# Shared network with stationary weight chunks and 512 moving tokens, without activation transposes

## The chip, the cores and the metric

The kernel runs on one core of one Trainium2 chip. The metric is the time of one execution in microseconds (us) of the device. Before the change three runs took 955.05, 955.87 and 956.75 us; their median is 955.87.

## The reference, cut to what matters

Input x has 4 x 512 tokens of 512 numbers, so 2,048 rows, here 16 tiles of 128 rows. All numbers are 32-bit floats.

```
x1 = x + 0.6 * sigmoid(si + sj + b) + 0.4 * layernorm(x)      # si, sj: ctx times two vectors of 128
h  = layernorm(x1)
shared = silu(h @ G.T) * (h @ U.T) @ D.T                      # 1408 hidden columns
shared = shared * sigmoid(h @ vec.T)
prob   = softmax(h @ gate_w.T)                                # 16 experts; the best 4, normed to sum 1
sparse = sum over the 4 experts e of a token: weight_e * (silu(h @ G_e.T) * (h @ U_e.T)) @ D_e.T    # 352 hidden
out = x1 + shared + sparse
```

## The kernel before, in words

The kernel is written by hand for the five engines: each has its own program, and semaphores order them. Nothing plans the order; it is what stands in each engine's program.

**Numbers.** A product of two 32-bit numbers is made from three TensorE matmuls (`three`, L958 to L962). Each operand is split into a high part, a copy rounded to TensorE's fp32r type, and a low part, the rest: high x high, high x low, low x high are summed in PSUM. ScalarE writes the high parts (a copy), VectorE the low ones (a subtraction). So weights pass from DRAM into `stage`, are split into `weights` (two buffers of high and low), and activations are split too.

**Units.** The 1,408 hidden columns of the shared network are cut into four units of 352, which have the shape of an expert. The work is then a list of steps, one for each pair of a unit and a tile of 128 tokens: 4 x 16 shared steps, then 72 steps of the experts (in this run), whose tiles are 128 gathered tokens of one expert.

**A step on TensorE** (`step`, L1007). `down` of the step before last (L993): the activations, transposed, are the stationary operand in three chunks of 128, 128 and 96 rows, the weights of 512 columns move: 9 matmuls into a PSUM bank `ps_y`. Then, in unit 0 and with the experts, `transpose_h` (L964): four transposes of the next tile's normalized rows into `ps_ht`. Then `up_or_gate` (L976) for the gate: the tile's transposed tokens `ht_hi`, `ht_lo` are stationary (four chunks of 128 of the 512 numbers), the weights of 352 columns move, 12 matmuls into `ps_g`. In unit 0 these are 370 columns, as 18 columns of the router and of the shared gate vector ride along. Then `transpose_act` (L985): three transposes of the product of the step before, `act_buf`, into `ps_at`. Then `up_or_gate` for up, 12 matmuls into `ps_u`.

**The other engines in a step.** ScalarE splits the high part of the transposed tokens (`ht_high`, L380) and of the transposed activations (`at_high`, L391), and makes silu from `ps_g` (`silu`, L396). VectorE subtracts for the low parts (`at_low`, `ht_low`), multiplies silu with `ps_u` (`product`, L618) and adds `ps_y` to the accumulator `acc` (`accumulate`, L628; in the first unit ScalarE copies instead, `keep_first`). At the start of a unit the weights of the next one are split (`split_hi` L370, `split_lo` L597): four chunks of gate and up, three of down. The split of unit 0 has its subtractions on GpSimd (L1116 to L1120).

**The start.** x is loaded in four groups of four tiles. VectorE makes the statistics (`x_stats`), Newton's steps for the inverse root (`norm_chain`, L568, small dependent operations) and coefficients; ScalarE makes tanh from `sj` and scales x; VectorE adds both (`x1_stats`, L553) and takes statistics of x1; after the second chain ScalarE writes the normalized rows into `hn_ring` (`h_rows`, L361), and TensorE transposes them. Tiles 0 to 3 come first; from tile 6 on the work is done a few steps ahead, in the steps of unit 0.

**Tokens.** In unit 0 GpSimd adds the two parts of the transposed tokens again (`keep_ht`, L1122) and SP stores them to `h_transposed` in DRAM (16 stores); in units 1 to 3 SP loads them back (`load_ht`, 48 loads), and they are split again.

**Routing.** VectorE's small operations on the logits are cut into parts and put behind steps 17 to 44 (`ROUTING`, L900). From them GpSimd writes 64 indirect transfers of slots (L1136), loads the slot table back, and gathers the normalized rows of each expert tile from DRAM (`gather`, L1149). Results of the experts are scaled by ScalarE and added to the output by GpSimd's indirect transfers (`scatter`, L1168); the shared rows are added by sixteen transfers (`add_shared`).

Of the kernel before, what the change touches and what calls it, by code (L numbers as in the profile page):

```python
# [22 lines left out]
UNITS_SHARED = 4  # L23
UNITS = UNITS_SHARED + E
EPS = 1e-5
MIX = 0.6


DOWN = [(c, min(P, I - c)) for c in range(0, I, P)]
GU_W, DN_W = 2 * I, H  # L30
LOGITS = E + 2
GU_ROOM = GU_W + LOGITS
UNIT_W = KC * GU_ROOM + len(DOWN) * DN_W
BUF_W = 2 * UNIT_W

CHUNKS = [(k * GU_ROOM, GU_W, P) for k in range(KC)]
CHUNKS += [(KC * GU_ROOM + c * DN_W, DN_W, rows) for c, (_, rows) in enumerate(DOWN)]
NCH = len(CHUNKS)
GU_CHUNKS, DN_CHUNKS = range(KC), range(KC, NCH)

SHARED_TILES = UNITS_SHARED * TILES

# [5 lines left out]
SENT = 4  # L48
NEWTON = 3
GUESS = float(0x5F3759DF)  # L50
GROUP = 4
GROUPS = TILES // GROUP
AHEAD = 6
SPLIT_FIRST = 12
COUNTS_STEP = 24
SLOT_COLS = SLOT_TILES + 2


def chunk(n, j):

    off, width, rows = CHUNKS[j]
    return off, width + (LOGITS if isinstance(n, int) and n == 0 and j < KC else 0), rows


def build(nc, x, ctx_t, w_ij, bias, gate_t, gu, dn, out):
    h_dram = nc.dram_tensor("h_rows", [TOKENS + P, H], F32, kind="Internal").ap()
    ht_dram = nc.dram_tensor("h_transposed", [TOKENS, H], F32, kind="Internal").ap()
# [3 lines left out]
    with ExitStack() as ctx:  # L71
        def sb(name, shape, dt):
            return ctx.enter_context(nc.sbuf_tensor(name, shape, dt))
# [4 lines left out]

        ident = sb("ident", [P, P], F32)
        stage = sb("stage", [P, NCH, GU_ROOM], F32)  # L80
        acc = sb("acc", [P, TILES * H], F32)
        h_ring = sb("h_ring", [P, 2, H], F32)
        ht_hi = sb("ht_hi", [P, 2, H], F32R)
        ht_lo = sb("ht_lo", [P, 2, H], F32R)
        ht_ring = sb("ht_ring", [P, 2, H], F32)
        act_buf = sb("act_buf", [P, len(DOWN) * P], F32)
        at_hi = sb("at_hi", [P, len(DOWN) * P], F32R)
        at_lo = sb("at_lo", [P, len(DOWN) * P], F32R)
# [4 lines left out]
        y_ring = sb("y_ring", [P, 2, H], F32)  # L93

# [3 lines left out]

        logits = sb("logits", [P, TILES, LOGITS], F32)
        prob = sb("prob", [P, TILES, E + SENT], F32)  # L100
        rest = sb("rest", [P, TILES, E + SENT], F32)
        top8 = sb("top8", [P, TILES, 8], F32)
        red = sb("red", [P, 4, TILES], F32)
        zneg = sb("zneg", [P, TILES], F32)
        mask = sb("mask", [P, TILES, E], F32)
        cw = sb("cw", [P, TILES, E], F32)
        count = sb("count", [P, 2, TILES, E], F32)
        before = sb("before", [P, TILES, E], F32)
        nth = sb("nth", [P, TILES, E], F32)
        work = sb("work", [P, SLOT_COLS * E], F32)  # L110
# [16 lines left out]


        ctx_sb = sb("ctx_sb", [P, TOKENS], F32)
        sj = sb("sj", [P, B * S], F32)  # L130
        si = sb("si", [P, TILES], F32)
        w_ij_sb = sb("w_ij_sb", [P, 2], F32)
        wj_rep = sb("wj_rep", [P, P], F32)
        bias_sb = sb("bias_sb", [P, 1], F32)
        hn_ring = sb("hn_ring", [P, GROUP, H], F32)
        tanh_ring = sb("tanh_ring", [P, 2, H], F32)
        zeros = sb("zeros", [P, H], F32)
        stats = sb("stats", [P, GROUP, 6], F32)

        mv = sb("mv", [P, 2, TILES + GROUP, 2], F32)  # L140
        rstd = sb("rstd", [P, 2, TILES + GROUP], F32)
        newton = sb("newton", [P, 2, 2, TILES + GROUP], F32)
        mr = sb("mr", [P, TILES], F32)
        coef = sb("coef", [P, 2, TILES], F32)
# [6 lines left out]
        ps_ht = [bank("ps_ht0"), bank("ps_ht1")]  # L151
        ps_g, ps_u = bank("ps_g"), bank("ps_u")
        ps_y = [bank("ps_y0"), bank("ps_y1")]
        ps_at, ps_r = bank("ps_at"), bank("ps_r")

        ps_si = [ps_r, ps_at, ps_g, ps_u]


        small_in, ctx_in = sem("small_in"), [sem("ctx_in0"), sem("ctx_in1")]
        x_in = [sem(f"x_in{g}") for g in range(GROUPS)]  # L160
        x1_out = [sem(f"x1_out{g}") for g in range(GROUPS)]
        hn_out = [sem(f"hn_out{q}") for q in range(GROUP)]
        pad_out = sem("pad_out")
        h_in = [sem("h_in0"), sem("h_in1")]
        gathered = [sem("gathered0"), sem("gathered1")]
        stage_in = [sem(f"stage_in{j}") for j in range(NCH)]
        slots_init, slots_out, slots_in = sem("slots_init"), sem("slots_out"), sem("slots_in")
        shared_out, scattered = sem("shared_out"), sem("scattered")

        consts, idents, passed, si_done = sem("consts"), sem("idents"), sem("passed"), sem("si_done")  # L170
        wj_ready, router_in, sj_done, sj_ready, si_ready = (
            sem("wj_ready"), sem("router_in"), sem("sj_done"), sem("sj_ready"), sem("si_ready"))

        tanh_ready, scaled_x, x1_done, h_ready = sem("tanh_ready"), sem("scaled_x"), sem("x1_done"), sem("h_ready")
        coefs_ready, chains_done = sem("coefs_ready"), sem("chains_done")
# [3 lines left out]
        ht_kept, ht_out = sem("ht_kept"), [sem("ht_out0"), sem("ht_out1")]  # L179
# [7 lines left out]
            sem("dve_step"), sem("exps_wanted"), sem("exps_done"), sem("counts_done"))  # L187
        mask_ready, slots_ready, walk_ready = sem("mask_ready"), sem("slots_ready"), sem("walk_ready")
        gather_row_ready, scatter_row_ready = sem("gather_row_ready"), sem("scatter_row_ready")

        block = ctx.enter_context(nc.Block())

        def alone(eng):


            eng.sem_inc(passed, 1)
# [61 lines left out]
        def _(sp):  # L258
# [48 lines left out]
            for t in range(GROUP):  # L307
                store_x1(t)
# [937 lines left out]
```

## Time and profile before

| what | value |
|---|---|
| median of three runs | 955.87 us (955.05 to 956.75) |
| span of the profiled execution | 953.2 us |
| TensorE, weight loads, VectorE, ScalarE, GpSimd busy | 96%, 89%, 49%, 40%, 36% of the span |
| first gate matmul | 34.95 us after the span's start |
| first down projection of an expert tile | 462.08 us |

The span goes from the first to the last instruction of one execution that the hardware profiler took; no time of its own outside the span is listed for it, and the median of the runs is 2.7 us longer. "Busy" of TensorE counts pipelined matmuls that overlap. An instruction's duration in a timeline is therefore longer than the distance to the next start; that distance is what a stream of matmuls costs. "Idle before" is what the engine waited for, and the name behind the arrow is what ended the wait.

### The profile page before, as it was taken

The numbers are of one execution on the slowest core, as the hardware profiler recorded it, in microseconds if no ns is written. First come the engines' busy times: TensorE is split into PE (matmuls) and PEld (weight loads), VectorE is DVE, ScalarE is ACT, GpSimd is POOL, SyncE is SP. The second block draws the span as 40 slices with busy tenths as digits, with TensorE's granted clock in tenths as the row PEclk, the third lists the DMA queues.
The fourth block names the chain that finished last, engine by engine and source line by source line (L and its number), as shares of the span: only waits on it lengthen the run. The fifth ranks groups of instructions, "written<-read, shape, count | busy, mean of one in ns | idle before, by whom it ended". The sixth has DMA issues, their size and how long they took to land.

```text
span 953.2 us, 21706 instructions
## 1 busy us (share of the span) xinstructions
PE 917.9 (96%) x5296; PEld 848.5 (89%) x5297; DVE 468.7 (49%) x957; ACT 382.7 (40%) x695; POOL 338.7 (36%) x413
## 2 busy tenths in 40 slices
PE   5599999999999999999999999999999999999994
PEld 4589899999999999999999999999999999999993
DVE  6876545556765655444544244443344334444221
ACT  5555455322422233222454345454445444554331
POOL 3321210000007775213344444444444444444442
PEclk9999999999999999999999999999999999999998
DMA  8543242311111154644775576764676566674443
GB/s 327 195 169 115 108 159 60 114 41 44 45 35 44 45 147 125 111 81 87 161 176 121 124 168 168 168 165 85 164 169 164 97 155 173 161 175 77 78 77 45
DMA packets 57535, 117.31 MB, mean 123 GB/s; under 512 B 9440, under 2 KB 9472, under 8 KB 57504
## 3 DMA queue, kind: packets, MB, share of 16 engines
q0 software_dynamic: 20896, 43.24, 25.7%
q1 hardware_dynamic: 35024, 70.57, 22.9%
q10 hardware_dynamic: 1584, 3.15, 0.9%
q8 instruction: 12, 0.20, 0.1%
q14 instruction: 19, 0.16, 0.0%
HBM read 80.60 MB, written 36.33 MB: 123 GB/s over the span
## 4 chain that ended last, share of the span: by engine, by line
PE 92%; DVE 4%; DMA 2%; issue 1%; ACT 1%; SPq 0%; POOL 0%; POOLq 0%; ACTq 0%; DVEq 0%
PE ps_y L960 10%; PE ps_y L961 10%; PE ps_y L962 10%; PE ps_g L960 9%; PE ps_g L962 9%; PE ps_g L961 9%; PE ps_u L960 9%; PE ps_u L961 9%; PE ps_u L962 9%; PE ps_at L990 5%; PE ps_ht L973 4%; DMA acc<-in_x 1%; DVE stats L537 1%; DVE acc L559 1%; DVE rstd L581 1%
## 5 line engine op out<-in xcount | busy, mean ns | idle before, releaser
L615 DVE TENSOR_TENSOR at_lo<-ps_at,at_hi 128x384 fp32r<-128x384 f32 x136 | 75.9, 558 | 344.8 <-ACT at_hi L394 344.2
L960 PE MATMUL ps_u<-weights,ht_hi 128*128 (+1 forms) x544 | 187.4, 344 | 0.0
L960 PE MATMUL ps_g<-weights,ht_hi 128*128 (+2 forms) x544 | 184.8, 340 | 1.4 <-DVE act_buf L621 0.7
L1176 POOL DMA_INDIRECT out_rows<-y_ring,scatter_row x72 | 114.3, 1587 | 200.3 <-ACT y_ring L413 128.2
L961 PE MATMUL ps_g<-weights,ht_hi 128*128 (+2 forms) x544 | 177.3, 326 | 0.0
L962 PE MATMUL ps_g<-weights,ht_lo 128*128 (+2 forms) x544 | 177.2, 326 | 0.0
L961 PE MATMUL ps_u<-weights,ht_hi 128*128 (+1 forms) x544 | 176.1, 324 | 0.0
L962 PE MATMUL ps_u<-weights,ht_lo 128*128 (+1 forms) x544 | 176.0, 323 | 0.0
L960 PE MATMUL ps_y<-weights,at_hi 128*128 (+3 forms) x408 | 162.1, 397 | 2.4 <-DVE at_lo L615 1.9
L961 PE MATMUL ps_y<-weights,at_hi 128*128 (+3 forms) x408 | 161.0, 395 | 0.0
L962 PE MATMUL ps_y<-weights,at_lo 128*128 (+3 forms) x408 | 159.9, 392 | 0.0
L394 ACT ACTIVATE at_hi<-ps_at 128x384 fp32r<-128x384 f32 x135 | 66.4, 492 | 229.8 <-PE ps_at L990 229.4
L1137 POOL DMA_INDIRECT slot_rows<-payload,slot_i x64 | 66.7, 1043 | 170.2 <-DVE slot_i L782 147.3
L413 ACT ACTIVATE y_ring<-ps_y,scatter_row 128x512 f32<-128x512 f32 x72 | 49.6, 690 | 170.9 <-PE ps_y L962 100.3
L1159 POOL DMA_INDIRECT h_ring<-h_rows,gather_row x74 | 83.5, 1128 | 68.7 <-POOL gather_row L1155 61.9
L960 PEld LDWEIGHTS ps_g<-weights,ht_hi 128*128 128x128 f32 x544 | 102.9, 189 | 4.3 <-DVE ht_lo L611 1.9
L961 PEld LDWEIGHTS ps_g<-weights,ht_hi 128*128 128x128 f32 x544 | 103.4, 190 | 2.3
L603 DVE TENSOR_TENSOR weights<-stage,weights 128x704 f32 (+5 forms) x133 | 102.0, 813 | 2.2 <-ACT weights L377 0.5
L962 PEld LDWEIGHTS ps_g<-weights,ht_lo 128*128 128x128 f32 x544 | 102.8, 189 | 0.0
L961 PEld LDWEIGHTS ps_u<-weights,ht_hi 128*128 128x128 f32 x544 | 102.8, 189 | 0.0
L960 PEld LDWEIGHTS ps_u<-weights,ht_hi 128*128 128x128 f32 x544 | 102.6, 189 | 0.0
L962 PEld LDWEIGHTS ps_u<-weights,ht_lo 128*128 128x128 f32 x544 | 102.4, 188 | 0.0
(156 smaller groups left out, 1237.5 us busy)
## 6 DMA issues: line engine op xcount, KB each, us to landing
stage<-in_gu SPq DMA_DIRECT2D x80, 352.0 KB, 4.9
h_ring<-h_transposed SPq DMA_DIRECT2D x48, 256.0 KB, 2.7
stage<-in_dn SPq DMA_DIRECT2D x40, 256.0 KB, 4.3
out_rows<-acc SPq DMA_DIRECT2D x16, 256.0 KB, 2.3
h_rows<-hn_ring SPq DMA_DIRECT2D x16, 256.0 KB, 2.0
h_transposed<-ht_ring SPq DMA_DIRECT2D x16, 256.0 KB, 2.3
out_rows<-acc POOLq DMA_DIRECT2D x16, 256.0 KB, 4.1
stage<-in_dn SPq DMA_DIRECT2D x20, 192.0 KB, 4.3
```

The costliest lines, as they stand in the source:

```text
L394: nc.scalar.activation(at_hi[:, :], ps_at[:, 0:len(DOWN) * P], ACT.Copy).then_inc(athi_done, 1)
L413: nc.scalar.activation(y_ring[:, b, :], ps_y[b][:, :], ACT.Copy, scale=scatter_row[:, b, 1:2].bitcast(F32)).then_inc(y_ready, 1)
L603: v.tensor_tensor(weights[0:rows, bass.ds(base + UNIT_W + off, width)], stage[0:rows, j, 0:width], weights[0:rows, bass.ds(base + off, wid ...
L615: v.tensor_tensor(at_lo[:, :], ps_at[:, 0:len(DOWN) * P], at_hi[:, :], ALU.subtract).then_inc(atlo_done, 1)
L960: pe.matmul(dst, lhs_hi, rhs_hi, start=start, stop=False)
L961: pe.matmul(dst, lhs_hi, rhs_lo, start=False, stop=False)
L962: return pe.matmul(dst, lhs_lo, rhs_hi, start=False, stop=stop)
L973: ins = pe.transpose(ps_ht[b % 2][:, k * P:(k + 1) * P], rows[:, k * P:(k + 1) * P], ident[:, :])
L990: ins = pe.transpose(ps_at[:, cs], act_buf[:, cs], ident[:, :])
L1137: pool.indirect_dma_start(slots_dram, bass.IndirectOffsetOnAxis(ap=slot_i[:, n:n + 1], axis=0), payload[:, n, :], None, bounds_check=SLOT_ ...
L1159: pool.indirect_dma_start(h_ring[:, b, :], None, h_dram, bass.IndirectOffsetOnAxis(ap=gather_row[:, b:b + 1], axis=0), bounds_check=TOKENS ...
L1176: pool.indirect_dma_start(out, bass.IndirectOffsetOnAxis(ap=scatter_row[:, b, 0:1], axis=0), y_ring[:, b, :], None, bounds_check=TOKENS + ...
```

## The change

The shared network is no longer cut into steps of the experts' shape. Its 1,408 hidden columns are 11 chunks of 128, its tokens four groups of 512. For a chunk and a group (a `q` of `SEQ`, 44 in all) the weights' 128 columns are the stationary operand, and the 512 transposed tokens of the group move: 12 matmuls for the gate, 12 for up. The result has the hidden columns on partitions, so silu times up is already what the down projection needs as its stationary operand; the transposes of the activations fall away. Down: for each of the four tiles three matmuls of 512 columns into one of four banks. The banks gather over the chunks of a block (3, 3, 3 and 2 chunks); then they are added to `acc`.

The transposed tokens of all four groups stay on chip, split (`sht_hi`, `sht_lo`). The experts' buffers lie on the place of the first groups, so their gathers wait for the 40th chunk. The router no longer rides along: after a group's tokens are split, 32 matmuls take tokens as stationary and both parts of the router's weights (36 columns) as moving operand. Normalizing goes by groups: in unit 0 VectorE and ScalarE prepare the next group's x1 at the group's first chunk, its rows at the second, its transposes at the third. The split of unit 0's weights goes from GpSimd to VectorE, in two parts (256 columns first). Routing is done in 14 of the chunks. x is loaded in single tiles for the first group. The expert steps keep their order; only their buffers and semaphores are renamed.

```diff
+BLOCKS = ((0, 1, 2), (3, 4, 5), (6, 7, 8), (9, 10))
+SEQ = [(u, g, c) for u, chunks in enumerate(BLOCKS) for g in range(GROUPS) for c in range(len(chunks))]
...
+            def silu(q):
+                act.wait_ge(gate_done, q + 1)
+                at_least(act, alo_done, q)
+                a.activation(sil[:, :], ps_g[:, :], ACT.Silu).then_inc(silu_done, 1)
+
+            def a_high(q):
+                act.wait_ge(prod_done, q + 1)
+                at_least(act, down_done, (q - 1) * GROUP)
+                a.activation(a_hi[:, q % 2, :], sil[:, :], ACT.Copy).then_inc(ahi_done, 1)
...
+            for q, (u, g, c) in enumerate(SEQ):
+                following = tiles_of(g + 1) if u == 0 and g + 1 < GROUPS else ()
+                if c == 0:
+                    for t in following:
+                        tanh_tile(t)
+                silu(q)
+                if c == 0:
+                    for t in following:
+                        scale_x(t)
+                if c == 2:
+                    for t in following:
+                        sht_high(t)
+                a_high(q)
+                if c == 0 and (u, g) > (0, 0) and (u, g) <= (1, 0):
+                    keep_first((g - 1) % GROUPS)
+                if c == 1:
+                    for t in following:
+                        h_rows(t)
+                next_unit(q)
...
+            for q, (u, g, c) in enumerate(SEQ):
+                n = g + 1 if u == 0 and g + 1 < GROUPS else None
+                if c == 1 and u > 0 and (u, g) > (1, 0):
+                    accumulate(*((u, g - 1) if g else (u - 1, GROUPS - 1)))
+                product(q)
+                if n is not None and c == 0:
+                    x1_stats(n * GROUP)
+                    x1_stats(n * GROUP + 1)
+                    a_low(q)
+                    x1_stats(n * GROUP + 2)
+                    then(x1_stats(n * GROUP + 3))
+                    moments(1, n)
+                    h_coefs(n)
+                elif n is not None and c == 2:
+                    for t in tiles_of(n):
+                        sht_low(t)
+                    a_low(q)
+                    if n + 1 < GROUPS:
+                        x_moments(n + 1)
+                        inverse_root(0, n + 1)
+                        x_coefs(n + 1)
+                    keep_logits(n)
+                else:
+                    a_low(q)
+                next_unit(q)
+                for part in ROUTING.get(q, ()):
+                    part()
...
+            def transpose_norm(t):
+                wait_h(pe, t)
+                at_least(pe, htlo_done, t - 1)
+                at_least(pe, logits_kept, t // GROUP)
+                transpose_rows(hn_ring[:, t % GROUP, :], ps_t[t % 2]).then_inc(ht_done, 1)
+
+            def route(g):
+
+                pe.wait_ge(htlo_done, (g + 1) * GROUP)
+                pe.wait_ge(wr_ready, 1)
+                for i in range(GROUP):
+                    cols = slice(i * P, (i + 1) * P)
+                    for k in range(KC):
+                        for half in (sht_hi, sht_lo):
+                            ins = pe.matmul(ps_r[:, i * 2 * LOGITS:(i + 1) * 2 * LOGITS], half[:, g, k, cols], wr[:, k, :],
...
+                    at = base + k * GU_ROOM + c * 2 * P + side * P
+                    ins = three(dst[:, :], weights[:, at:at + P], weights[:, at + UNIT_W:at + UNIT_W + P],
+                                sht_hi[:, g, k, :], sht_lo[:, g, k, :], k == 0, k == KC - 1)
...
+                    cs = slice(i * P, (i + 1) * P)
+                    ins = three(ps_y[i][:, :], a_hi[:, q % 2, cs], a_lo[:, q % 2, cs], weights[:, at:at + DN_W],
+                                weights[:, at + UNIT_W:at + UNIT_W + DN_W], c == 0, last)
...
+            for q, (u, g, c) in enumerate(SEQ):
+                if u == 0 and g > 0 and c == 0:
+                    route(g)
...
+                at_least(pe, silu_done, q)
+                gate_or_up(q, 0, ps_g).then_inc(gate_done, 1)
+                at_least(pe, prod_done, q)
+                gate_or_up(q, 1, ps_u).then_inc(up_done, 1)
+                if u == 0 and c == 2 and g + 1 < GROUPS:
+                    for t in tiles_of(g + 1):
+                        transpose_norm(t)
...
+                if q:
+                    down(q - 1)
```

## Rows read from the trace of the kernel before

**Rows 1.** The page: busy time of each engine, and the chain that ended last.

```profile
PE 917.9 (96%) x5296; PEld 848.5 (89%) x5297; DVE 468.7 (49%) x957; ACT 382.7 (40%) x695; POOL 338.7 (36%) x413
...
PE 92%; DVE 4%; DMA 2%; issue 1%; ACT 1%; SPq 0%; POOL 0%; POOLq 0%; ACTq 0%; DVEq 0%
```

**Rows 2.** Stretches by stage: stretch, length, busy us of each engine, clock, DMA share, GB/s.

```profile
34.94:143.00 108.06, 105.45 (x602) 97.33 (x603) 70.50 (x160) 59.15 (x105) 20.73 (x16) 1.00 0.42 150
143.00:450.48 307.48, 307.48 (x1757) 286.35 (x1756) 174.96 (x405) 87.83 (x173) 83.59 (x85) 1.00 0.31 76
```

**Rows 3.** TensorE's timeline, one step of unit 2: start, duration, line, out<-in, shape.

```profile
250.28 0.49 PE L990 MATMUL ps_at<-ident,act_buf 128*128 128x128 f32 x3
250.53 0.41 PE L960 MATMUL ps_u<-weights,ht_hi 128*128 128x352 f32 x1
250.78 0.32 PE L961 MATMUL ps_u<-weights,ht_hi 128*128 128x352 f32 x1
...
252.39 0.32 PE L962 MATMUL ps_u<-weights,ht_lo 128*128 128x352 f32 x1
252.55 0.42 PE L960 MATMUL ps_y<-weights,at_hi 128*128 128x512 f32 x1
252.81 0.40 PE L961 MATMUL ps_y<-weights,at_hi 128*128 128x512 f32 x1
...
254.68 0.33 PE L960 MATMUL ps_g<-weights,ht_hi 128*128 128x352 f32 x1
```

**Rows 4.** TensorE's timeline: transposes of normalized rows; the first expert down projection.

```profile
133.33 0.60 PE L973 MATMUL ps_ht<-ident,hn_ring 128*128 128x128 f32 x4
133.69 0.42 PE L960 MATMUL ps_g<-weights,ht_hi 128*128 128x370 f32 x1
...
462.08 0.49 PE L960 MATMUL ps_y<-weights,at_hi 128*128 x1
```

**Rows 5.** Timeline of the start, all engines, with idle time and what ended it.

```profile
10.14 1.71 PE L1039 MATMUL ps_r<-w_ij_sb,ctx_sb 128*128 128x1 f32 x8
...
19.36 10.46 POOL L1119 TENSOR_TENSOR weights<-stage,weights 128x722 fp32r<-128x722 f32 x7 [13.77 <-ACT weights L377]
...
19.79 0.69 DVE L537 BATCH_NORM_STATS2 stats<-acc 128x6 f32<-128x512 f32 x1
...
23.19 1.51 DVE L576 TENSOR_SCALAR newton<-mv 128x8 f32<-128x8 f32 x1
...
30.88 0.17 DVE L581 SCALAR_TENSOR_TENSOR rstd<-newton,rstd 128x8 f32<-128x8 f32 x1
...
34.95 0.68 PE L960 MATMUL ps_g<-weights,ht_hi 128*128 128x370 f32 x1 [0.64 <-DVE ht_lo L611]
...
36.04 0.51 PE L960 MATMUL ps_g<-weights,ht_hi 128*128 128x370 f32 x1
...
37.58 0.51 PE L962 MATMUL ps_g<-weights,ht_lo 128*128 128x370 f32 x1
```

**Rows 6.** VectorE by line and shape: count, busy us, mean ns, idle before.

```profile
L611 DVE TENSOR_TENSOR ht_lo<-ps_ht,ht_hi 128x512 fp32r<-128x512 f32 x89 | 60.6, 681 | 2.1 <-ACT ht_hi L388 2.1
...
L633 DVE TENSOR_TENSOR acc<-ps_y,acc 128x512 f32<-128x512 f32 x36 | 24.8, 690 | 45.1 <-PE ps_y L962 45.1
...
L603 DVE TENSOR_TENSOR weights<-stage,weights 128x704 fp32r<-128x704 f32 x20 | 17.7, 925 | 0.5 <-ACT weights L377 0.5
```

**Rows 7.** ScalarE by line and shape.

```profile
L388 ACT ACTIVATE ht_hi<-ps_ht 128x512 fp32r<-128x512 f32 x89 | 53.2, 597 | 62.8 <-issue 53.6 <-PE ps_ht L973 9.2
...
L377 ACT ACTIVATE weights<-stage 128x704 fp32r<-128x704 f32 x20 | 14.2, 790 | 0.0
L367 ACT ACTIVATE hn_ring<-acc,mr,rstd 128x512 f32<-128x512 f32 x16 | 12.9, 814 | 15.3 <-DVE mr L586 15.3
```

**Rows 8.** GpSimd's timeline: the first and the last of 64 slot writes.

```profile
288.83 1.08 POOL L1137 DMA_INDIRECT slot_rows<-payload,slot_i  x1 [147.29 <-DVE slot_i L782]
...
377.46 0.98 POOL L1137 DMA_INDIRECT slot_rows<-payload,slot_i  x1 [0.30 <-issue]
```

More of the change, by code:

```diff
@@ L455, in _ @@
             scale_x(0)
+            tanh_tile(2)
             scale_x(1)
[L457 to L469 removed]
@@ new lines, in first_part, with second_part, expert_step @@
+            def first_part(n, unit):
+                at_least(act, e_up, n)
+                split_hi(GU_CHUNKS, unit)
+            def second_part(n, unit):
+                if isinstance(n, int):
+                    act.wait_ge(down_done, NQ * GROUP)
+                else:
+                    act.wait_ge(e_down, n - 1)
+                split_hi(DN_CHUNKS, unit)
+            def expert_step(n, b):
+                if isinstance(n, int) and n == 0:
+                    step(n, b, None, lambda: first_part(n, UNITS_SHARED + 1))
@@ L862, in _ @@
[L862 to L870 removed]
+            x_moments(0)
+            inverse_root(0, 0, range(1))
+            dve.wait_ge(si_done, 1)
+            v.tensor_scalar(si[:, 0:GROUP], ps_g[:, 0:GROUP], bias_sb[:, 0:1], 0.5, ALU.add,
+                            ALU.mult).then_inc(si_ready, 1)
@@ L1067, in _ @@
-            step(SHARED_TILES - 2, 0, base, base)
-            step(SHARED_TILES - 1, 1, base, base, "gathered")
-            pe.wait_ge(walk_ready, 1)
-            def expert_step(s, b):
-                n = s - SHARED_TILES
-                unit = walked(pe, UNIT_AT, n)
-                now = pe.snap(buffer_of(unit))
-                chunks = unit * NCH + len(GU_CHUNKS)
-                before = base if isinstance(s, int) else pe.snap(buffer_of(walked(pe, UNIT_AT, n - 2)))
-                step(s, b, now, before, "gathered", chunks)
+            for t in tiles_of(0):
+                transpose_norm(t)
@@ new lines, in transpose_act, with e_down_tile @@
+            def transpose_act(n):
+                pe.wait_ge(e_prod, n + 1)
+                if isinstance(n, int) and n == 0:
+                    pe.wait_ge(acc_done, UNITS_SHARED * TILES)
+                else:
+                    pe.wait_ge(e_atlo, n)
+                for c in range(len(DOWN)):
+                    cs = slice(c * P, (c + 1) * P)
+                    ins = pe.transpose(ps_at[:, cs], act_buf[:, cs], ident[:, :])
+                ins.then_inc(e_at, 1)
+            def e_down_tile(n, b, base):
+                pe.wait_ge(e_atlo, n + 1)
+                for c, (_, rows) in enumerate(DOWN):
+                    at = base + (DN_AT + c * DN_W)
+                    cs = slice(c * P, (c + 1) * P)
+                    ins = three(ps_y[b][:, :], at_hi[0:rows, cs], at_lo[0:rows, cs], weights[0:rows, bass.ds(at, H)],
+                                weights[0:rows, bass.ds(at + UNIT_W, H)], c == 0, c == len(DOWN) - 1)
+                ins.then_inc(e_down, 1)
@@ L1087, in _ @@
+            transpose_act(tiles - 1)
+            e_down_tile(tiles - 1, 1, last)
         @block.gpsimd
```

1048 lines of the change are left out of this document (514 added, 534 removed).

## The prediction

> **What bounds the kernel now.** I read the page's first part, then the chain that ended last: TensorE is busy for 96% of the span and holds 92% of the chain [rows 1]. Busy time of pipelined matmuls proves little, so I went on to the stretches by stage. From the end of unit 0 to the first expert tile TensorE has no idle time at all, while VectorE is busy for 57% and ScalarE for 29% of it [rows 2]: this stage is paid by the start-to-start distance (the pitch) of TensorE's instructions and by nothing else. In the PE timeline of one such step the pitch is plain. A 352-column matmul takes (252.39 - 250.78) / 10 = 0.161 us, a 512-column one (254.68 - 252.81) / 8 = 0.234 us, so both cost 0.457 ns a column; each weight load is hidden. The three transposes of the activations take 0.25 us and the matmul behind them starts 0.09 us late, 0.33 together [rows 3]. Four transposes of normalized rows take 0.36 us [rows 4], and with a delay of the same kind, 0.08, cost 0.44. The start is another matter: the first gate matmul stands at 34.95 us, held by VectorE's chain of small operations, of which those beside GpSimd's split take over 1 us each instead of 0.17 [rows 5].
>
> The end point of my comparison is the start of the first expert tile's down projection, at 462.08 us [rows 4]. By then the old kernel has done all shared work, transposed three expert tiles and run gate and up of two. From there on both kernels do the same, step by step in the same order, so I carry those 491.1 us over unchanged.
>
> **The change, by its parts.**
>
> Matmuls of the shared network. Before: 64 steps of 24 x 352 + 9 x 512 columns (the third down chunk has 96 rows, but its columns cost the full time), and 18 router columns in 192 matmuls: 839,000 columns. After: 11 chunks x 4 groups x 36 matmuls = 1,584 of 512, 811,000 columns, since 1,408 is 11 whole chunks. At the pitch of [rows 3] that is 383.5 us before and 1,584 x 0.2335 = 369.9 after: 13.6 us saved. The pitch rests on the down matmuls, which move weights past stationary activations; now weights stand and tokens move. Bounds: 0.2335 for all (nothing below is in sight, since time goes with columns), and 0.26, the distance of the one matmul that follows a change of operands (252.55 to 252.81). I take 0.2335: eight of nine show it, and each of them loads new weights too.
>
> Transposes of the activations: 64 x 0.33 = 21.1 us [rows 3] go, and nothing replaces them on TensorE; the product comes out transposed already.
>
> Transposes of normalized rows: 64 tiles as before; group 0's stand before the first gate, so 12 x 0.44 = 5.3 us [rows 4] lie behind it instead of 15 x 0.44 = 6.6. Saved: 1.3.
>
> Router apart: 32 matmuls of 36 columns for each group; three groups lie behind the first gate, 96 matmuls. By columns alone they are 36 x 0.457 = 0.016 us each (1.6 us), but each changes its 128 weight columns. The nearest rows with the same load are the transposes, 0.36 / 4 = 0.09 [rows 4], and as an upper end the one-column matmuls at the start, 1.71 / 8 = 0.214 [rows 5], which ran while TensorE was at its slower pitch. I take 0.09: 8.6 us (1.6 to 20.5). The Trainium skill ("TensorE: Matmul & The Clock Gate", section "LDWEIGHTS (loading the stationary operand)") states that a load takes its columns over 1.2 GHz, an estimated 0.107 us here: 10.3 us instead of 8.6. No row shows a narrow fp32r matmul at the full pitch, so this is left open.
>
> The start. Today's moments of x1 wait behind x_stats and seven stretched operations: GpSimd's seven subtractions lie at 19.36 to 29.82. The change gives these to VectorE, so the chain runs at 0.2 us an operation. x lands as now; ScalarE's four tanh and four scalings end as now, so the last x1 statistics end at about 20.5 (19.79 + 0.69 [rows 5]). Moments 0.5, twelve operations 2.4: 23.4. Rows by two engines: 24.2 to 25. But now all four tiles come before the first gate. VectorE splits 256 columns of four chunks first (1.4), then the four tiles pass through two banks: transposes 0.8 each at the slow pitch, copy 0.60 [rows 7], subtraction 0.68 [rows 6]; the last subtraction ends at about 30.2. Then group 0's 32 router matmuls, at the slow pitch 0.18 each, 5.8: first gate at 36.0, against 34.95: 1.05 us lost. If the router runs at 0.09 it is 33; if the weights land late, 39.5.
>
> The three group changes in unit 0. Say T is the start of the first gate of a group; a gate, an up and a down take 2.8 each. VectorE: product to 6.3, four x1 tiles with statistics (2 x 0.70 each) with the split of the activations between (to 12.6), moments 0.8, twelve operations 2.4: 15.8. Only then the second chunk's product, to 16.5 (nominal 14.7); TensorE wants it at 19.6. ScalarE copies it (17.1), writes four rows at 0.81 [rows 7] to 20.4, and only then does the third silu, to 21.0. Up ends at 22.4, two transposes follow; the third must wait for the first tile's copy and subtraction (24.1), the fourth for the second's (24.8), and the down behind them starts at 25.2 instead of 24.2: 1.1 us of stall. In the first change there is no down in front, so product and silu are later by the same working: 0.4 + 2.4 = 2.8. Sum 5.0; the upper end is the second rival's.
>
> Covers in units 1 to 3. Per chunk of 8.4 us VectorE has product and split, 1.4; per group four accumulations of 0.69 [rows 6]; and the routing, hidden before in 24 steps [rows 2], now stands in 14 chunks, two old parts to most. The tightest place is where four splits of 768 columns (0.93 x 768 / 704 = 1.0 each [rows 6]), the mask and the routing weights (eight operations, 2.4) and four accumulations meet: the next product is then done 17.7 us after that chunk's start, and TensorE needs it at 19.6. So this is free, with 2 us to spare; if VectorE were 20% slower there, about 1 us would show. ScalarE does 1.2 a chunk and splits of 0.79 x 768 / 704 = 0.86 [rows 7]. GpSimd's slot writes take 288.8 to 378.4 now [rows 8]; they would start at about 250 and end at 345, and the gathers, which now wait for the 40th chunk because their tiles lie on the tokens' place, start at 388. SP loses 64 transfers of tokens; its waits for weights come at the same places in the stream, and the fetch has two thirds of a unit, 60 us. The h_transposed traffic costs nothing today (no idle of TensorE), so dropping it gains nothing.
>
> Handover: three transposes 1.3, two expert tiles 48 x 0.161 = 7.7, one transposition of activations 0.33, and 0.4 because the last group's accumulations and scalings stand before VectorE's subtraction and first product: 9.8. Counting the tokens: 0.9.
>
> Sum: 36.0 + 369.9 + 5.3 + 8.6 + 5.0 + 0.9 + 9.8 = 435.5 us, against 462.08: 26.6 less. Seen as differences: -13.6 columns, -21.1 and -1.3 transposes, +8.6 router, +1.05 start, -0.2 the remaining stalls (5.4 against 5.6 today). The profiled span of 953.2 becomes 926.6. The median of the runs is 955.87, 2.7 above that span, for what lies around it: **929**.
>
> **Rivals.**
>
> Stalls at the group changes: each change runs wholly serial, four times transposes, copy, subtraction and hops, 4 x 1.92 = 7.7, less 1.8 counted above, 5.9 of stall; and after it TensorE falls back to the pitch of the start, where ten matmuls had 0.308 instead of 0.170 [rows 5], 1.4 more. 3 x 7.3 = 21.9 instead of 5.0: 946. For it: two banks only, and one VectorE with product, subtraction and statistics in one order. Against: the second tile's work overlaps the first's on three engines. The Trainium skill (same page, section "Part 4: PE-mode transpose") says that transposes don't count as activity for the clock gate, which would favour this; against it stand the granted clock of 1.00 in unit 0 [rows 2], where each step holds seven transposes.
>
> Slower: the turned operands cost TensorE its pitch. If every matmul had the 0.26 of the one after a change of operands [rows 3], 1,584 x 0.0265 = 42 us are added: 971. It decides from 0.2335 + 26.6 / 1,584 = 0.250 on. For it: the whole saving rests on a pitch measured with the operands the other way round, and the moving tokens now come from a second tensor. Against: all 512-column matmuls after the first keep 0.2335 although each loads other weights.
>
> That it doesn't remove what it says: if TensorE's time were waits anyway, dropping transposes would change nothing; [rows 2] rules that out.
>
> **How the numbers follow.** Forecast 0.63, group changes 0.22, slower 0.08, about equal through both at once 0.03, better than 921 by a cheaper router and start 0.04. The range goes from 921 (router at 1.6, start at 33) to 947, which takes in the second case. What this kernel's runs tell from no change is about 0.2%, 2 us: faster 0.89, same 0.03, slower 0.08.
>
> **What would show it.** A pitch of 0.2335 in gate, up and down of the shared units; 0.09 in the router; the first gate near 36; three gaps of 1 to 3 us in unit 0 before a down, none in units 1 to 3; the first expert down near 435 and 491 us after it. A pitch above 0.25, or gaps that return with every chunk, would make it wrong.

## The result and the profile after

The changed kernel takes 929.54 us (926.67 to 931.15, four runs), the kernel before 955.98 us in runs on the same chip. The ratio is 0.9723, with a 95% interval of 0.9709 to 0.9738. The forecast was 929. Its total was met, but only because several wrong terms cancelled; the larger part of this text is about those.

The page of the kernel after: busy time, the granted clock in 40 slices, the chain that ended last.

```profile
span 929.4 us, 19184 instructions
PE 894.8 (96%) x4704; PEld 785.9 (85%) x4705; DVE 427.4 (46%) x906; ACT 347.8 (37%) x609; POOL 313.1 (34%) x390
...
PEclk9799989999999999999999999999999999999998
...
PE 92%; DVE 4%; issue 2%; DMA 1%; ACT 1%; POOL 0%; ACTq 0%; SPq 0%; POOLq 0%; DVEq 0%
```

Against [rows 1] TensorE has 592 instructions fewer and the same share of busy time and of the chain: it bounded the kernel and still does. New is the digit row of the clock, where the second and the sixth slice show 7 and 8.

The stretches of the kernel after (stretch, length, busy us of each engine, granted clock, DMA share, GB/s), chosen by what TensorE does in them: the router of group 0 and the matmuls behind it; behind the second group change the router and the gate after it; behind the third the gate; from there to the first expert down; the rest.

```profile
29.20:36.10 6.90, 6.85 (x33) 6.86 (x33) 4.34 (x8) 5.83 (x11) 0.00 (x0) 0.50 0.88 312
36.10:42.20 6.10, 6.10 (x15) 4.76 (x16) 5.36 (x23) 0.60 (x1) 0.00 (x0) 0.50 0.30 113
...
95.60:99.10 3.50, 3.50 (x34) 3.50 (x32) 3.23 (x14) 0.98 (x2) 0.00 (x0) 1.00 0.00 0
99.10:103.40 4.30, 4.30 (x14) 3.35 (x14) 1.64 (x10) 0.00 (x0) 0.00 (x0) 0.63 0.00 0
...
132.90:138.00 5.10, 5.10 (x14) 3.99 (x15) 0.47 (x2) 0.00 (x0) 0.00 (x0) 0.52 0.00 0
138.00:437.80 299.80, 297.55 (x1328) 245.63 (x1327) 153.75 (x349) 73.42 (x123) 90.49 (x89) 1.00 0.20 47
437.80:929.40 491.60, 474.67 (x2821) 439.59 (x2821) 191.94 (x314) 211.75 (x381) 218.34 (x284) 0.99 0.62 137
```

The first down projection of an expert tile starts at 437.80 us, where it stood at 462.08 [rows 4]: 24.3 us earlier. Behind it come 491.6 us, carried over as 491.1. That the two agree is luck too. TensorE now waits twice at the start of this part, first for the rows that a gather fetches, then for VectorE's subtraction, where the kernel before has no wait until its last two steps:

```profile
441.78 0.66 PE L1016 MATMUL ps_t<-ident,h_ring 128*128 128x128 f32 x4 [1.63 <-DMA h_ring<-h_rows,gather_row]
...
448.92 0.49 PE L1010 MATMUL ps_y<-weights,at_hi 128*128 x1 [2.14 <-DVE at_lo L955]
```

Against these 3.8 us the expert steps behind them run a little faster: 200 us hold 1,198 matmuls (475.7 to 675.7), where 200 us of the kernel before hold 1,187 (500 to 700). Why is open.

In [rows 2] the shared units 1 to 3 had no idle time of TensorE at all; now 299.80 - 297.55 = 2.25 us are idle, handover included, though that stretch is shorter. And four times in unit 0 a stretch of matmuls stands at a granted clock between 0.50 and 0.63, where 0.50 is the lower level, 1.2 GHz. [Rows 2] have 1.00 for all of unit 0, though by the pitch in [rows 5] its first gate ran at the lower level too.

TensorE's timeline of the kernel after (start, duration, line, out<-in, shape): the router of group 0, a gate, an up and a down, and the transposes, router and gate of the first group change.

```profile
29.25 0.40 PE L1033 MATMUL ps_t<-wr,sht_hi 128*128 128x36 f32 x1 [1.41 <-DVE sht_lo L643]
...
35.88 0.38 PE L1033 MATMUL ps_t<-wr,sht_lo 128*128 128x36 f32 x1
36.10 0.77 PE L1010 MATMUL ps_g<-sht_hi,weights 128*128 128x512 f32 x1
...
44.52 0.39 PE L1010 MATMUL ps_g<-sht_hi,weights 128*128 128x512 f32 x1
...
49.96 0.39 PE L1010 MATMUL ps_y<-weights,a_hi 128*128 128x512 f32 x1
...
52.68 0.39 PE L1010 MATMUL ps_g<-sht_hi,weights 128*128 128x512 f32 x1
...
58.12 1.03 PE L1016 MATMUL ps_t<-ident,hn_ring 128*128 128x128 f32 x8
60.46 1.23 PE L1016 MATMUL ps_t<-ident,hn_ring 128*128 128x128 f32 x8 [1.30 <-issue]
61.44 0.48 PE L1010 MATMUL ps_y<-weights,a_hi 128*128 128x512 f32 x1
...
64.30 0.18 PE L1033 MATMUL ps_t<-wr,sht_hi 128*128 128x36 f32 x1
...
67.68 0.26 PE L1033 MATMUL ps_t<-wr,sht_lo 128*128 128x36 f32 x1
67.79 0.49 PE L1010 MATMUL ps_g<-sht_hi,weights 128*128 128x512 f32 x1
```

From 44.52 to 49.96 gate and up take 24 intervals, so the pitch of a 512-column matmul is 5.44 / 24 = 0.2267 us, less than the 0.234 of [rows 3]. The 12 down matmuls from 49.96 to 52.68 have the same 2.72 / 12 = 0.2267 behind matmuls of their own width, so here it doesn't matter which operand moves. The router's 32 matmuls go from 64.30 to 67.79: 3.49 us, or 0.109 each.

### The profile page after: what moved, and what is told of

Read it like the earlier page. It is cut to its first block, busy times and chain, and to the rows that moved or that the text cites. A ratio compares the mean times of both kernels' runs of the same rounds, so it can differ in the third digit from the quotient of the medians.

```text
span 929.4 us, 19184 instructions
## 1 busy us (share of the span) xinstructions
PE 894.8 (96%) x4704; PEld 785.9 (85%) x4705; DVE 427.4 (46%) x906; ACT 347.8 (37%) x609; POOL 313.1 (34%) x390
## 4 chain that ended last, share of the span: by engine, by line
PE 92%; DVE 4%; issue 2%; DMA 1%; ACT 1%; POOL 0%; ACTq 0%; SPq 0%; POOLq 0%; DVEq 0%
PE ps_y L1010 10%; PE ps_y L1011 9%; PE ps_y L1012 9%; PE ps_g L1010 9%; PE ps_g L1011 9%; PE ps_g L1012 9%; PE ps_u L1010 9%; PE ps_u L1011 9%; PE ps_u L1012 9%; PE ps_t L1016 4%; PE ps_y L1129 2%; PE ps_t L1033 2%; DMA acc<-in_x 1%; DMA out_rows<-y_ring,scatter_row 1%; DVE stats L583 0%
## 5 line engine op out<-in xcount | busy, mean ns | idle before, releaser
L1196 POOL DMA_INDIRECT slot_rows<-payload,slot_i x64 | 67.6, 1056 | 274.0 <-DVE slot_i L815 252.8
L651 DVE TENSOR_TENSOR weights<-stage,weights 128x704 f32 (+6 forms) x136 | 100.9, 791 | 15.4 <-ACT weights L403 13.7
L1010 PE MATMUL ps_g<-weights,ht_hi 128*128 x288 | 99.0, 344 | 0.8 <-DVE act_buf L961 0.8
L1010 PE MATMUL ps_u<-weights,ht_hi 128*128 x288 | 98.5, 342 | 0.0
L1011 PE MATMUL ps_g<-weights,ht_hi 128*128 x288 | 93.5, 325 | 0.0
L673 DVE TENSOR_TENSOR sil<-sil,ps_u 128x512 f32<-128x512 f32 x44 | 30.2, 687 | 136.0 <-PE ps_u L1012 132.8
L1012 PE MATMUL ps_g<-weights,ht_lo 128*128 x288 | 92.7, 322 | 0.0
L1012 PE MATMUL ps_u<-weights,ht_lo 128*128 x288 | 92.4, 321 | 0.0
L1011 PE MATMUL ps_u<-weights,ht_hi 128*128 x288 | 92.4, 321 | 0.0
L1010 PE MATMUL ps_y<-weights,at_hi 128*128 (+1 forms) x216 | 85.8, 397 | 4.7 <-DVE at_lo L955 3.8
L403 ACT ACTIVATE weights<-stage 128x704 f32 (+6 forms) x136 | 86.5, 710 | 3.2 <-issue 3.1
L1011 PE MATMUL ps_y<-weights,at_hi 128*128 (+1 forms) x216 | 85.5, 396 | 0.0
L1012 PE MATMUL ps_y<-weights,at_lo 128*128 (+1 forms) x216 | 84.3, 390 | 0.0
L1010 PE MATMUL ps_g<-sht_hi,weights 128*128 128x512 f32 x176 | 71.6, 407 | 0.0
L1011 PE MATMUL ps_g<-sht_lo,weights 128*128 128x512 f32 x176 | 71.0, 403 | 0.0
L1012 PE MATMUL ps_g<-sht_hi,weights 128*128 128x512 f32 x176 | 70.9, 403 | 0.0
```

What stands on the lines that cost most here:

```text
L403: a.activation(weights[0:rows, bass.ds(base + off, width)], stage[0:rows, off:off + width], ACT.Copy).then_inc(hi_done, 1)
L651: v.tensor_tensor(weights[0:rows, bass.ds(base + UNIT_W + off, width)], stage[0:rows, off:off + width], weights[0:rows, bass.ds(base + off ...
L673: v.tensor_tensor(sil[:, :], sil[:, :], ps_u[:, :], ALU.mult).then_inc(prod_done, 1)
L1010: pe.matmul(dst, lhs_hi, rhs_hi, start=start, stop=False)
L1011: pe.matmul(dst, lhs_hi, rhs_lo, start=False, stop=False)
L1012: return pe.matmul(dst, lhs_lo, rhs_hi, start=False, stop=stop)
```

## The experiments

What the profile left open: what makes the clock fall in unit 0, what a matmul's pitch consists of, whether the transposes were worth what was put down for them, and why TensorE waits in unit 1. For the clock there were two theories: A, the router's long run of narrow matmuls does it; B, the waits between the transposes at a group change do it.

**The router behind the wide matmuls.** Each group's router goes from ahead of its first gate to behind its first up, so that it no longer follows the transposes and their waits.

```diff
-            route(0)
...
-                if u == 0 and g > 0 and c == 0:
-                    route(g)
+                if u == 0 and c == 0:
+                    pe.wait_ge(htlo_done, (g + 1) * GROUP)
...
                 gate_or_up(q, 1, ps_u).then_inc(up_done, 1)
+                if u == 0 and c == 0:
+                    route(g)
```

> Only change against the changed kernel: each group's 32 router matmuls stand after the up of the group's first chunk instead of ahead of its gate, and the logits are kept a chunk later. Theory A (the router's narrow matmuls, one after another, are what let TensorE's granted clock fall to 0.50): the slow stretches behind the second and third group change go (4.9 us: 4.34 and 5.10 us for gates that take 2.72 otherwise, and 4.42 for a router of 3.49), and the start gains about 3 to 4, since group 0's router (6.85 us at the slow pitch) stands behind matmuls that bring the clock back. Span about 921, time about 921.5. Theory B (the waits between the transposes let the clock fall, the router only happens to come next): the gates behind the second and third change stay slow at 4 to 5 us each; only the start gains 3 to 4: about 926. Each router keeps about 0.109 us a matmul in both.

Measured: 926.48 us (925.99 to 927.49), ratio to before 0.9695 (0.9679 to 0.9711). Stretches of this kernel, columns as above: router of group 0, the matmuls behind it; transposes and waits of the first change with what follows; router of group 3, the matmuls behind it.

```profile
37.73:41.75 4.02, 4.02 (x33) 4.02 (x32) 3.25 (x16) 1.24 (x2) 0.00 (x0) 0.86 0.46 172
41.75:46.50 4.75, 4.75 (x12) 3.78 (x13) 4.65 (x8) 2.21 (x4) 0.00 (x0) 0.50 0.35 132
58.15:64.00 5.85, 4.83 (x29) 3.96 (x28) 4.48 (x8) 4.21 (x8) 0.00 (x0) 1.00 0.00 0
...
131.98:135.47 3.49, 3.49 (x34) 3.49 (x32) 1.38 (x2) 0.63 (x1) 0.00 (x0) 1.00 0.00 0
135.47:139.90 4.43, 4.43 (x15) 3.51 (x14) 0.00 (x0) 1.79 (x3) 0.00 (x0) 0.61 0.01 4
```

B falls: the transposes and their 1.0 us of idle time are followed by matmuls at clock 1.00. The clock falls behind the router, although TensorE was busy without a gap ahead of it, in it and after it. But A's number is missed as well: it took for granted that the router is harmless behind wide matmuls, and it is not. Routers 0 and 3 were followed by the lower clock, 1 and 2 were not. By its time alone this run would have spoken for B, whose forecast was 926; the profile decides against it. Both theories had counted on 3 to 4 us from the start, and in these profiles they did not come. The first gate now begins at 30.68 instead of 36.10, and the router, partly at the higher clock, takes 4.02 instead of 6.85. But the matmuls behind it are slow again, and the first transposes start at 58.15, where they stood at 58.12. In these two profiles the gain lies at groups 2 and 3: no lower clock behind router 2 and a shorter one at router 3, together 3.3 us. As the lower clock comes and goes from one execution to the next, that isn't shown to be a merit of the edit.

**The transposes in two halves.** Two tiles are transposed between gate and up, two behind up, so that no tile waits for a bank.

```diff
                 gate_or_up(q, 0, ps_g).then_inc(gate_done, 1)
+                if u == 0 and c == 2 and g + 1 < GROUPS:
+                    for t in tiles_of(g + 1)[:2]:
+                        transpose_norm(t)
...
-                    for t in tiles_of(g + 1):
+                    for t in tiles_of(g + 1)[2:]:
                         transpose_norm(t)
```

VectorE's first two `sht_low` go ahead of the product accordingly.

> Only change: in a group's third chunk, the first two tiles' transposes stand between gate and up, the other two behind up, with VectorE's two subtractions ahead of the product. The two PSUM banks are then free again when the third tile comes. Theory (the group change's stall is the wait of the third and fourth tile for the two banks): the stretches of sixteen transposes, 3.32, 3.04 and 3.04 us now, fall to about 1.5 us in two pieces, 4.9 us in all: about 924.5 if the slow clock behind the second and third change comes from the router (A), about 920 if it comes from these waits and so goes too (B). Rival for the stall: the normalized rows come late (ScalarE), then the wait only moves ahead of the first transposes and nothing is gained: 929.5.

Measured: 928.44 us (925.33 to 930.93), ratio 0.9715 (0.9688 to 0.9742). Stretches: the second router and the gate behind it; the third router and the matmuls behind it.

```profile
93.64:97.70 4.06, 4.06 (x33) 4.06 (x32) 3.72 (x17) 1.07 (x2) 0.00 (x0) 0.85 0.00 0
97.70:102.97 5.27, 5.27 (x14) 4.11 (x14) 1.35 (x8) 0.00 (x0) 0.00 (x0) 0.50 0.00 0
126.71:130.20 3.49, 3.49 (x33) 3.48 (x32) 0.00 (x0) 0.00 (x0) 0.00 (x0) 1.00 0.00 0
130.20:134.60 4.40, 4.40 (x14) 3.48 (x14) 0.47 (x2) 0.00 (x0) 0.00 (x0) 0.61 0.00 0
```

The transposes of the three changes fall from 9.4 to 5.1 us, as the working of the stalls wants. In the first change TensorE then waits 0.94 us for the rows, wanted earlier now, so that there the rival came true in part. Between the two profiled executions 3.2 us are gained (spans of 929.4 and 926.2), between the medians only 1.1, and the times of both kernels spread by more than that; so the medians don't settle what the halves are worth. All three routers are now followed by the lower clock, the second and third with no wait ahead of them. That speaks against B a second time.

**Two matmuls of 256 columns for one of 512**, in gate and up.

```diff
-                for k in range(KC):
-                    at = base + k * GU_ROOM + c * 2 * P + side * P
-                    ins = three(dst[:, :], weights[:, at:at + P], weights[:, at + UNIT_W:at + UNIT_W + P],
-                                sht_hi[:, g, k, :], sht_lo[:, g, k, :], k == 0, k == KC - 1)
+                for cs in (slice(0, GT // 2), slice(GT // 2, GT)):
+                    for k in range(KC):
+                        at = base + k * GU_ROOM + c * 2 * P + side * P
+                        ins = three(dst[:, cs], weights[:, at:at + P], weights[:, at + UNIT_W:at + UNIT_W + P],
+                                    sht_hi[:, g, k, cs], sht_lo[:, g, k, cs], k == 0, k == KC - 1)
```

> Only change: every gate and up matmul of the shared network (1,056 of 512 columns) is made as two of 256 columns, which load the same weights twice. Theory of a fixed price (a matmul costs 13.4 ns plus columns over 2.4 GHz, as 0.2267 us for 512 columns, 0.161 for 352 and 0.169 for 370 have it): pitch 0.120, 1,056 x 13.4 ns = 14 us more, 943.7. Theory of the prediction (time goes with columns alone, 0.457 ns): pitch 0.114 to 0.117, 0 to 5 us more. Theory of loads (a matmul of 256 columns can't hide its weight load; the router shows 0.109 as the floor): 0.120 or more, not told apart from the first by the pitch alone if it stays near 0.120; above 0.13 it would be this one.

Measured: 943.46 us (941.27 to 944.26), ratio 0.9869 (0.9852 to 0.9885): 13.9 us more than the changed kernel. Its TensorE timeline, one gate:

```profile
145.54 0.28 PE L1010 MATMUL ps_g<-sht_hi,weights 128*128 128x256 f32 x1
145.65 0.28 PE L1011 MATMUL ps_g<-sht_lo,weights 128*128 128x256 f32 x1
...
148.41 0.28 PE L1010 MATMUL ps_u<-sht_hi,weights 128*128 128x256 f32 x1
```

24 matmuls take 2.87 us, 0.120 each, so two halves cost 0.239 where one whole costs 0.227. 1,056 more matmuls at 0.013 make 13.9. The pitch is thus columns over 2.4 GHz and a fixed 0.013 us: 512 / 2,400 + 0.013 = 0.227, 256 / 2,400 + 0.013 = 0.120, and 352 / 2,400 + 0.013 = 0.160 for the 0.161 of [rows 3]. The Trainium skill ("TensorE: Matmul & The Clock Gate", section "Wait — 56ns, not 53.3ns?") names the same form with a fixed part of about 2.5 ns. By that figure the 1,584 matmuls would take an estimated 342 us, while 359 were measured; for these fp32r matmuls the measured 13 ns decide.

**Three transposes back in every chunk** of units 1 to 3, 96 in all (of a constant, the result is not used).

```diff
                 gate_or_up(q, 0, ps_g).then_inc(gate_done, 1)
+                if u > 0:
+                    for i in range(3):
+                        pe.transpose(ps_t[1][:, i * P:(i + 1) * P], ident[:, :], ident[:, :])
```

> Only change: in each of the 32 chunks of units 1 to 3 three transposes of 128 x 128 into a PSUM bank that is free there are put back between gate and up (nothing reads them). Theory (the dropped transposes of the activations were worth 0.33 us for three on TensorE's path): 32 x 0.33 = 10.6 us more, 940. Rival (TensorE's stream hides such short work, or the gain came from the waits around the transposes and not from their time on TensorE): 0 to 3 us more, 929.5 to 932.

Measured: 939.28 us (939.09 to 939.59), ratio 0.9829 (0.9813 to 0.9846): 9.7 us more. Its TensorE timeline, one chunk:

```profile
167.84 0.49 PE L1096 MATMUL ps_t<-ident 128*128 128x128 f32 x3
168.08 0.48 PE L1010 MATMUL ps_u<-sht_hi,weights 128*128 128x512 f32 x1
168.40 0.39 PE L1011 MATMUL ps_u<-sht_lo,weights 128*128 128x512 f32 x1
...
170.92 0.39 PE L1010 MATMUL ps_y<-weights,a_hi 128*128 128x512 f32 x1
```

The three take 0.24, and the twelve matmuls behind them 2.84 instead of 12 x 0.2267 = 2.72: 0.36 together (by the medians 9.7 / 32 = 0.30), close to the 0.33 for which they were put down. Here lies the error of the pitch: the matmuls of [rows 3] stood behind narrower ones, and such a run carries 0.1 us more than a run among its like. The 0.234 was a property of the place, not of the matmul.

**The routing in other chunks.** The routing weights (`combine`) go one chunk later, one placing too, so that VectorE's accumulations stand behind less.

```diff
-                12: (softmax_start,), 13: (softmax_end,), 14: (largest, choose), 15: (make_mask, combine),
+                12: (softmax_start,), 13: (softmax_end,), 14: (largest, choose), 15: (make_mask,), 16: (combine,),
...
-                21: (lambda: place(1), lambda: place(2)), 22: (lambda: place(3), slot_numbers),
+                21: (lambda: place(1),), 22: (lambda: place(2), lambda: place(3), slot_numbers),
```

What it is to mend is seen in the changed kernel, VectorE's timeline and then TensorE's, chunk 15 (in brackets: idle time before, and what ended it):

```profile
192.11 3.56 DVE L651 TENSOR_TENSOR weights<-stage,weights 128x768 fp32r<-128x768 f32 x4
195.59 0.28 DVE L734 TENSOR_SCALAR tables<-tables 128x256 f32<-128x256 f32 x1
...
197.78 0.25 DVE L744 RECIPROCAL sgate<-zneg 128x16 f32<-128x16 f32 x1
198.06 3.08 DVE L684 TENSOR_TENSOR acc<-ps_y,acc 128x512 f32<-128x512 f32 x4
...
198.90 0.47 PE L1010 MATMUL ps_y<-weights,a_hi 128*128 128x512 f32 x1 [0.89 <-DVE acc L684]
```

The down of a block's first chunk writes the four banks anew and so needs the accumulations of the group before. They stood behind four splits and seven routing operations.

> Only change against the changed kernel: two parts of VectorE's routing move one chunk later (the routing weights behind the accumulations instead of ahead of them, and one of two placings likewise). Theory (the only idle time of TensorE in units 1 to 3, 1.06 and 0.37 us ahead of a down whose banks are not yet free, with 0.38 us lost in each of these downs, comes from accumulations that stand behind these parts on VectorE): 2.2 us less, time about 927.3. Rival (the slow accumulations themselves, 0.77 us each, set it): no change, 929.5.

Measured: 925.37 us (924.13 to 926.08), ratio 0.9684 (0.9671 to 0.9697). In TensorE's waits `acc` at L684 (1.1 us in the changed kernel, 2.4 with the slower matmuls around it) is gone. That explains 2.4 of the 4.2 us gained. In its profile only one router of the three is followed by the lower clock, two in the changed kernel's; so much of the rest as this makes up is no merit of the edit.

**The router in four pieces.** The edit of the first experiment, and each group's 32 matmuls cut into four runs of 8, behind gate and up of the group's first two chunks.

```diff
-            def route(g):
+            def route(g, pieces):
...
                 gate_or_up(q, 0, ps_g).then_inc(gate_done, 1)
+                if u == 0 and c < 2:
+                    route(g, [2 * c])
...
                 gate_or_up(q, 1, ps_u).then_inc(up_done, 1)
+                if u == 0 and c < 2:
+                    route(g, [2 * c + 1])
```

> As e1_route_late, but the 32 router matmuls of a group are cut into four pieces of eight, behind gate and up of the group's first and second chunk, so that 12 wide matmuls stand between two pieces. Theory A (an unbroken run of 32 narrow matmuls lets the granted clock fall): no slow stretch after the start; against e1 the gates behind the first and last router (5.27, 2.96 and a down of 4.43, where 2.72 is the full pitch) come back: 4.5 to 5 us less than e1's 926.5, about 921.7. Theory C (any router matmul in the stream does it, by their number): slow stretches stay, about 926.

Measured: 923.47 us (921.35 to 926.16), ratio 0.9671 (0.9651 to 0.969). Stretches: all of unit 0 behind its first gate, and in it the part with routers 1 to 3; then TensorE's timeline around one piece.

```profile
34.46:140.00 105.54, 102.47 (x532) 86.11 (x530) 62.77 (x179) 51.40 (x83) 0.00 (x0) 1.00 0.22 81
58.00:140.00 82.00, 79.96 (x411) 67.12 (x409) 45.73 (x125) 40.35 (x65) 0.00 (x0) 1.00 0.17 62
```

```profile
63.19 0.18 PE L1031 MATMUL ps_t<-wr,sht_hi 128*128 128x36 f32 x1
...
64.00 0.49 PE L1010 MATMUL ps_u<-sht_hi,weights 128*128 128x512 f32 x1
```

The same 128 matmuls run, and the clock stays at 1.00 through all four groups. A piece costs 0.81 us, 0.101 a matmul. The transposes at the group changes stand as in the changed kernel, with waits of 1.0 us, and the clock keeps 1.00 behind them too. So at the router A holds in a narrower form: not the router's work lowers the clock, but the length of its run without wide matmuls. Eight groups in pieces, here and in the next kernel, were never followed by it, against 13 of the 19 whole runs of 32 that began at 1.00 in the six other profiles. The time lies between the two forecasts, 921.7 of A and 926 of C, and its five runs reach from one to the other; it is the profile that decides.

**Three edits at once**: pieces, halves of the transposes, and the routing.

> e6_route_pieces, e2_spread and e5_routing together. If the three costs are independent: 921.7 for the router's pieces, less 4.5 to 5 for the waits of the group changes, less 2.2 for the routing: about 914.5 to 915. If the clock falls for another reason than the unbroken run of the router: 919 or more.

Measured: 916.74 us (916.16 to 917.73), ratio 0.9601 (0.9588 to 0.9615), 1.4% below the changed kernel and the fastest version here. Its stretches behind the first gate of unit 0:

```profile
33.40:49.00 15.60, 15.60 (x86) 13.33 (x85) 13.95 (x49) 5.95 (x10) 0.00 (x0) 1.00 0.47 169
49.00:140.00 91.00, 90.42 (x469) 76.41 (x468) 52.99 (x139) 47.41 (x78) 0.00 (x0) 1.00 0.21 76
```

In these 106.6 us only 0.6 us of idle time is left and no stretch at the lower clock; no wait for `acc` is left either. Against the pieces alone it is 6.7 us less, and 6.7 to 7.2 had been put down for the halves and the routing together. The forecast of 914.5 to 915 was missed by about 2 us, as the pieces alone had already missed theirs.

## Why the prediction was right, and where it was not

The forecast case happened: TensorE's instructions set the time, and fewer columns and no transposes of activations shorten it. From the first gate to the first expert down it said 435.5 - 36.0 = 399.5 us and the trace has 437.80 - 36.10 = 401.7. Term by term this is luck in good part:

| term | predicted | measured | difference |
|---|---|---|---|
| 1,584 wide matmuls | 369.9 | 1,584 x 0.2267 = 359.1 | -10.8 |
| transposes at the group changes, with their stalls | 10.3 | 3.32 + 3.04 + 3.04 = 9.4 | -0.9 |
| three routers (0.9 of the third at the lower clock) | 8.6 | 3.49 + 3.49 + 4.42 = 11.4 | +2.8 |
| wide matmuls at the lower clock | 0 | 3.0 + 1.6 + 2.4 = 7.0 | +7.0 |
| wide runs behind breaks | in the transposes' row, 0.08 a tile | 0.65 | +0.7 |
| lost at two waits in unit 1 and at what follows them | 0 | 2.4 | +2.4 |
| count and handover | 10.7 | 11.7 | +1.0 |

- **The pitch was the mis-sized term.** 0.2335 was put down, 0.2267 measured. The row was read rightly, but it mixed the price of a matmul with that of its place behind narrow ones, which the change takes away. The bound "nothing below is in sight, since time goes with columns" was wrong: there is a fixed 0.013 us, so 352 and 512 columns at equal cost a column was itself the sign that the 512 carried something else. The rival with 0.26 for turned operands did not happen.
- **The transposes of activations** were worth what was said; putting three back cost 0.36 at 0.33 predicted.
- **The router** has 0.109, not 0.09. The estimate from the Trainium skill ("TensorE: Matmul & The Clock Gate", section "LDWEIGHTS (loading the stationary operand)"), 0.107, was nearer than the row of the transposes. What no term held is that its run lowers the clock for the gate behind it. The rival of the stalls had the lower clock behind a group change, 1.4 us each, but from the waits of the transposes, and behind those the clock kept 1.00; it also made the changes wholly serial, which the 1.30 us of wait at 60.46 refutes.
- **The stalls at the group changes** have the cause that was worked out: the third tile waits for copy and subtraction of the first. Their sizes are right only in the second and third change, 1.0 us of wait each for 1.1; the first has 1.30 where 2.8 was put down. (The "64 tiles" of normalized rows are 16 tiles of four transposes each; the sum goes by 12 and 15 tiles and is right.)
- **Units 1 to 3**: "free, with 2 us to spare" missed. It weighed the product, which is wanted at 19.6, and not the accumulations in front of it, which the down needs some 6 us sooner. A queue has as many deadlines as it has readers.
- **The start** was predicted at 36.0 and lies at 36.10, but two errors of 1 us cancel in it. The last subtraction was to end at 30.2, and the router already begins at 29.25; its 32 matmuls were to take 5.8, 0.18 each, and take 6.85, 0.214 each, which is the upper end that the prediction gave. VectorE's chain is the one described. VectorE's timeline of the changed kernel:

```profile
19.49 0.69 DVE L583 BATCH_NORM_STATS2 stats<-acc 128x6 f32<-128x512 f32 x1
...
20.63 0.17 DVE L612 TENSOR_SCALAR newton<-mv 128x4 f32<-128x4 f32 x1
...
22.81 0.16 DVE L632 SCALAR_TENSOR_TENSOR mr<-mv,rstd 128x4 f32<-128x4 f32 x1
```

  The operations that took 1.51 beside GpSimd's split [rows 5] take 0.17 without it. Slot writes run from 258 to 347 and gathers start at 390, where 250, 345 and 388 were expected. Up to the first expert down they bound nothing; behind it TensorE waits for a gather, 1.63 us at 441.78. GpSimd issues it at 432.96, behind transfers of shared rows that waited 2.86 us for VectorE's last accumulations. The prediction had neither this wait nor the 2.14 us at 448.92.
- **The handover** is 1.2 us longer than put down: where 0.4 us were set aside for VectorE's order, TensorE waits 0.80 us for its product and 0.35 at the first down.

Open: why the expert steps run faster than before, why a run of matmuls behind narrower ones carries its extra 0.1 us, and what in unit 1 would become late next. That the round trip of the tokens through DRAM was free was not tried by putting it back.

## What to carry to other kernels

Take the price of an instruction from a row where it stands among its like, and check with a second size that the cost a column fits; a pitch read behind another kind of work carries that work's price. Spread long runs of narrow matmuls between wide ones, even if their count stays the same, and look at the granted clock behind them, not only at the engine's busy time. When work of a queue is moved, list every reader of what that queue makes and the time at which each wants it, not the last one only.

## What the runs showed that was not expected

- 32 router matmuls of 36 columns, TensorE busy all the time, were followed in some executions by a gate or down of 4 to 5 us at a mean granted clock of 0.50 to 0.63, and not in others: in two of three groups behind the start of the changed kernel's profile, three of three with the transposes halved, one of three with the routing moved. Runs of 8 between wide matmuls were followed by none in the two profiles that have them. In the changed kernel it costs 1.6 us at one group and 3.3 at another. What spreads the changed kernel's times over 4.5 us (926.67 to 931.15) is open: the pieces alone spread by 4.8 (921.35 to 926.16), and the granted clock of the fastest and the slowest of these runs is alike, 0.995 and 0.994.
- Long runs of narrow matmuls are not the only thing that the lower clock follows. In the profiles with the routing moved and with all three edits it also stands at 0.50 for 3.4 us in the first expert steps, from 436.7 and from 428.1 us on. No router runs there, but TensorE had waited three times in the steps before (0.79, 0.46 and 1.74; 0.79, 0.34 and 1.54 us). The other profiles have waits like these and keep 1.00, so what decides it is open.
- The transposes at the group changes did not lower it: three changes of sixteen transposes each, with 1 us of idle time, kept 1.00. The Trainium skill ("TensorE: Matmul & The Clock Gate", section "Part 4: PE-mode transpose") says that they don't count as busy time in the same way; at these changes that had no price.
